# Sums and output parts of a pairwise-product kernel placed unit by unit, and folds made in place

### What does this kernel compute?

```python
# feat_emb: (2048, 32, 64); kernel: (64, 496, 64); W: (256, 496); b: (256,)
rows, cols = np.triu_indices(32, k=1)          # 496 pairs of fields
p = feat_emb[:, rows, :]
q = feat_emb[:, cols, :]
pij = jnp.einsum('bpe,dpe,bpd->bp', p, kernel, q)
y = pij @ W.T + b
```

### Which lines change?

Groups, units and jobs stay the same; what changes is where each job stands and where its data lie.

- `plan()` walks over the units in order and gives each at most one new job (a round or a part of y). A round of a quad group is due 11 units after the group's first unit, the rounds of an in group after 7; the parts of y are due at fixed units (`Y_DUE`, counted from the start of their own tile, so those from 124 on stand in the next tile). Two jobs are 3 units apart; where 3 or more wait, a round and a part of y may be 2 apart.
- The first half of a job's rows is issued before its unit, the second after the unit behind it. The row halves no longer alternate. A round waits for the one before it to end.
- The products go into two buffers, `firsts` (6 groups deep) and `seconds` (4 deep), and GpSimd adds the second into the first, in place of a third buffer. The rows of x and of the stationary operand are ordered by 16 instead of 32 to match.
- VectorE waits for its buffer per unit instead of per group. ScalarE saves a bank only when the part of y that reads its old contents has ended. The very last store of y goes over two queues.
- Paths for adds by DMA and for products by GpSimd are in the program, but their lists (`DMA_GROUPS`, `HALVED`, `POOL_UNITS`) are empty.

```diff
-PRODUCT_RING = 3
-FOLD_RING = 4
+FIRST_RING = 6
+SECOND_RING = 4
+DMA_RING = 4
...
-VISITS = {g + (2 if kind == "in" else 4 if g + 1 in IN_GROUP else 3): g for g, (kind, a, u) in enumerate(GROUPS)}
-VISITS = dict(sorted(VISITS.items()))
-
-Y_AT = {27: (0, 0), 28: (0, 1), 29: (0, 2), 34: (0, 3), 35: (1, 0), 36: (1, 1), 37: (1, 2), 38: (1, 3)}
-SUM_ORDER = list(VISITS.values())
...
+FIRST_DMA = (0, 0)
+DMA_GROUPS = ()
+HALVED = ()
+POOL_UNITS = ()
+LAG = {"pool": 11, "in": 7, "dma": 14, "halved": 16, "bank": 4}
+LATE = {"pool": 19, "in": 10, "dma": 20, "halved": 22, "y": 8}
+Y_DUE = {(0, 0): 109, (0, 1): 120, (0, 2): 137, (0, 3): 147, (1, 0): 158, (1, 1): 171, (1, 2): 201, (1, 3): 216}
+SPACING, CROWD = 3, 3
 LAST_UNFOLDED = (29, 30)
...
+def plan():
+    waiting, placed, rounds, last, before, free = [], {}, {}, -SPACING, None, 0
+    for now in range(7 * N):
+        t, at = divmod(now, N)
+        if at % GROUP == 0:
+            g = at // GROUP
+            kind = "in" if GROUPS[g][0] == "in" else "halved" if g in HALF_OF else "dma" if g in DMA_GROUPS else "pool"
+            due, late = now + LAG[kind], now + LATE[kind]
+            if kind == "in":
+                waiting += [(due, late, t, ("sum", g, 0)), (due, late + SPACING, t, ("sum", g, 1))]
+            elif kind != "halved":
+                waiting.append((due, late, t, ("sum", g, 0)))
+            elif HALF_OF[g]:
+                waiting.append((due, late, t, ("halved", *next(pair for pair in HALVED if g in pair))))
+        for (o, k), due in Y_DUE.items():
+            if now % N == due % N and now >= due:
+                waiting.append((now, now + LATE["y"], (now - due) // N, ("y", o, k)))
+        ready = [w for w in waiting if w[0] <= now and (w[3][0] == "y" or now >= free)
+                 and now - last >= (SPACING if (w[3][0] == "y") == (before == "y") or len(waiting) < CROWD else 2)]
+        if not ready:
+            continue
+        best = min(ready, key=lambda w: (w[1], w[2:]))
+        waiting.remove(best)
+        last, before, (_, _, of, item) = now, best[3][0], best
+        placed[of, item] = now - N * of
+        if item[0] == "y":
+            continue
+        done = rounds.setdefault(of, [])
+        done += item[1:] if item[0] == "halved" else item[1:2] if item[2] == 0 else ()
+        if (len(done) % BANK_GROUPS == 0 or len(done) == G) and (item[0] == "halved" or GROUPS[item[1]][0] != "in" or item[2] == 1):
+            free = now + LAG["bank"]
+    return dict(sorted((at, item) for (of, item), at in placed.items() if of == 4))
+SLOTS = plan()
+ROUNDS = [item[1:] if item[0] == "halved" else item[1:2] for item in SLOTS.values() if item[0] != "y"]
+SUM_ORDER = list(dict.fromkeys(g for groups in ROUNDS for g in groups))
+BANK_ENDS = [max(at for at, item in SLOTS.items() if item[0] != "y" and item[1] in SUM_ORDER[BANK_GROUPS * k:BANK_GROUPS * k + BANK_GROUPS])
+             for k in range(BANKS)]
+Y_ENDS = [max(at for at, item in SLOTS.items() if item[:2] == ("y", o)) for o in range(2)]
+LAST_Y = {107: 0, 111: 1, 121: 2}
+def tail(t, g):
+    return t == TILES - 1 and all(at >= N - 1 for at, item in SLOTS.items()
+                                  if item[0] != "y" and g in (item[1:] if item[0] == "halved" else item[1:2]))
...
+def how_folded(t, g):
+    if GROUPS[g][0] == "in" or t == TILES - 1 and g in LAST_UNFOLDED:
+        return None
+    return "dma" if g in DMA_GROUPS and not tail(t, g) and (t, g) > FIRST_DMA else "pool"
...
-        products = sb("products", [128, PRODUCT_RING, GROUP, 2, COLS])
-        folds = sb("folds", [128, FOLD_RING, 2, 2 * COLS])
+        firsts = sb("firsts", [128, FIRST_RING, 2, 2 * COLS])
+        seconds = sb("seconds", [128, SECOND_RING, 2, 2 * COLS])
...
+        def home(t, g, i):
+            at = G * t + g
+            return (firsts[:, at % FIRST_RING], seconds[:, at % SECOND_RING])[i % 2][:, i // 2, :]
+        def wait_home(eng, t, g, i):
+            before = G * t + g - (FIRST_RING, SECOND_RING)[i % 2]
+            if before >= 0:
+                if i % 2 and how_folded(*divmod(before, G)):
+                    wait_second_added(eng, *divmod(before, G))
+                else:
+                    eng.wait_ge(rounds_summed, summed(*divmod(before, G)))
...
+            def half_sums(t, g, c, h):
 
                 nonlocal rounds
-                if second:
+                if h == 0:
+                    if rounds:
+                        pe.wait_ge(rounds_summed, rounds)
+                    if c == 0:
+                        wait_bank(t, g)
+                    if how_folded(t, g):
+                        wait_second_added(pe, t, g)
+                    else:
+                        wait_products(pe, t, g)
+                    sum_rows(t, g, c, slice(0, 64), 0, True).then_inc(sums_half_done, 1)
+                    rounds += 1
+                else:
                     pe.wait_ge(sums_half_done, rounds)
-                elif c == 0:
-                    sum_wait(t, g)
-                mm = sum_rows(t, g, c, slice(64 * h, 64 * h + 64), 64 * h, not second)
-                if not second:
-                    mm.then_inc(sums_half_done, 1)
+                    sum_rows(t, g, c, slice(64, 128), 64, False).then_inc(rounds_summed, 1)
...
             rounds = parts = 0
+            open_halves = []
             for t in range(TILES):
                 for g in range(G):
                     wait_inputs(t, g)
-                    if (t, g) == (0, min(VISITS)):
-                        pe.wait_ge(consts_landed, 32)
-                    which = (t, VISITS[g]) if g in VISITS else (t - 1, VISITS.get(g + G))
-                    part = (t, *Y_AT[g]) if g in Y_AT else (t - 1, *Y_AT.get(g + G, ()))
-                    if which[0] < 0 or which[1] is None:
-                        two_units(t, g, 0, None, 0)
-                    else:
-                        two_units(t, g, 0, partial(half_sums, *which, 0), rounds % 2)
-                    if which[0] >= 0 and which[1] is not None and not folded(*which):
-                        two_units(t, g, 2, partial(half_sums, *which, 1), rounds % 2)
-                    elif part[0] >= 0 and len(part) == 3:
-                        two_units(t, g, 2, partial(half_y, *part), parts % 2)
-                    else:
-                        two_units(t, g, 2, None, 0)
-
+                    for i in range(GROUP):
+                        if (t, GROUP * g + i) == (0, min(SLOTS)):
+                            pe.wait_ge(consts_landed, 32)
+                        begun = beside(t, g, i)
+                        for what in begun[:1]:
+                            what(0)
+                        half_terms(t, g, i, 1, False)
+                        half_terms(t, g, i, 0, True)
+                        for what in open_halves:
+                            what(1)
+                        for what in begun[1:]:
+                            begun[0](1)
+                            what(0)
+                        open_halves = begun[-1:]
+
+            for what in open_halves:
+                what(1)
             last = TILES - 1
-            last_y = (y_ps[:, :], terms[(N * TILES - 3) % TERM_RING][:, 0, :])
-            sum_group(last, 28)
-            pe.wait_ge(products_ready, N * TILES - 2)
+            remaining = [g for g in SUM_ORDER if tail(last, g)]
+            for g in remaining[:-2]:
+                sum_group(last, g)
+            pe.wait_ge(products_ready, units_by(False, last, G - 1, 1))
             for k in range(BANKS - 1):
-                y_part(1, k, last_y[1])
-            sum_group(last, 29)
-            sum_group(last, 30)
+                y_part(1, k)
+            pe.wait_ge(y_parts_done, parts)
+            for k in range(BANKS - 1):
+                if k not in LAST_Y.values():
+                    y_part(0, k)
+            for g in remaining[-2:]:
+                sum_group(last, g)
             pe.wait_ge(sums_saved, BANKS * TILES)
             for o in range(2):
-                y_part(o, BANKS - 1, last_y[o]).then_inc(y_ready, 1)
+                y_part(o, BANKS - 1).then_inc(last_y_ready, 1)
...
-                for g, (kind, a, u) in enumerate(GROUPS):
-                    if kind == "quad" and a == u + 1:
-                        dve.wait_ge(quad_landed[u], 16 * (t + 1))
-                    if kind == "in":
-                        dve.wait_ge(in_landed, 16 * (3 * t + a + 1))
-                    before = G * t + g - PRODUCT_RING
-                    if before >= 0:
-                        if folded(*divmod(before, G)):
-                            dve.wait_ge(folds_ready, FOLD_AT[divmod(before, G)] + 1)
-                        else:
-                            dve.wait_ge(groups_summed, summed(*divmod(before, G)))
+                for g in range(G):
+                    wait_factor(dve, t, g)
                     for i in range(GROUP):
-                        n = N * t + GROUP * g + i
```

(138 more changed lines are left out.)

180 lines of the change are left out of this document (119 added, 61 removed).

### What did one profiled run look like?

How to read it: one execution, slowest core, us unless ns; L and a number is a source line. 1 busy time by engine, 2 the same in 40 slices (tenths; PEclk the granted TensorE clock), 3 DMA queues, 4 the chain that set the end, 5 groups by cost and what they waited for, 6 DMA issues and landing times.

```text
span 607.4 us, 22199 instructions
## 1 busy us (share of the span) xinstructions
PE 597.1 (98%) x10576; PEld 287.4 (47%) x10576; DVE 568.6 (94%) x496; ACT 16.2 (3%) x25; POOL 503.1 (83%) x114
## 2 busy tenths in 40 slices
PE   6999999999999999999999999999999999999997
PEld 1344444455455454445545545444445545444551
DVE  4999999999999999999999999999999899999982
ACT  0001000000000000000000000000000000000001
POOL 1979699889995979979999569996999677999680
PEclk9999999999999999999999999999999999999999
DMA  8994600163206150044310633006340245000000
GB/s 336 419 417 171 244 2 2 53 262 107 71 20 218 38 217 2 3 168 173 103 49 19 228 114 132 2 2 244 112 134 21 63 166 175 2 2 3 3 2 36
DMA packets 13482, 68.89 MB, mean 113 GB/s; under 512 B 1616, under 2 KB 1744, under 8 KB 11344
## 3 DMA queue, kind: packets, MB, share of 16 engines
q1 hardware_dynamic: 10368, 56.63, 25.8%
q10 hardware_dynamic: 3024, 10.84, 4.5%
HBM read 65.37 MB, written 2.10 MB: 111 GB/s over the span
## 4 chain that ended last, share of the span: by engine, by line
PE 98%; DMA 1%; ACT 1%; issue 0%; ACTq 0%
PE terms L247 78%; PE sums L277 16%; PE y_ps L315 4%; DMA k_sb<-in_k 1%; PE terms L344 0%; ACT L419 0%; ACT pair_sums L419 0%; PE y_ps L344 0%; ACT y_sb L423 0%; ACT products L423 0%; ACTq L425 0%; ACTq L422 0%; ACTq L418 0%
## 5 line engine op out<-in xcount | busy, mean ns | idle before, releaser
L247 PE MATMUL terms<-x_sb,k_sb 64*32 64x512 f32 x7936 | 588.0, 594 | 5.6 <-DMA k_sb<-in_k 5.4
L408 POOL TENSOR_TENSOR folds<-products 128x2048 f32<-128x2048 f32 x110 | 502.9, 4596 | 87.6 <-DVE products L398 86.8
L398 DVE TENSOR_TENSOR products<-terms,quad_x 128x1024 f32<-128x1024 f32 x448 | 514.5, 1215 | 26.2 <-PE terms L247 25.3
L247 PEld LDWEIGHTS terms<-x_sb,k_sb 64*32 64x32 f32 x7936 | 211.8, 106 | 234.0 <-issue 82.2
L277 PE MATMUL sums<-folds,sel_sb 64*32 64x512 f32 x1752 | 227.4, 589 | 0.5 <-ACT pair_sums L419 0.5
L277 PEld LDWEIGHTS sums<-folds,sel_sb 64*32 64x32 f32 x1752 | 55.9, 107 | 55.4 <-issue 29.8
L398 DVE TENSOR_TENSOR products<-terms,inner_x 128x1024 f32<-128x1024 f32 x48 | 55.5, 1217 | 1.6 <-PE terms L247 1.6
L315 PE MATMUL y_ps<-pair_sums,wt_sb 64*32 64x512 f32 x432 | 56.1, 589 | 0.0
L277 PE MATMUL sums<-products,sel_sb 64*32 64x512 f32 (+1 forms) x416 | 51.3, 589 | 0.0
L419 ACT COPY pair_sums<-sums 128x512 f32<-128x512 f32 x16 | 9.4, 586 | 451.9 <-PE sums L277 451.9
L277 PEld LDWEIGHTS sums<-products,sel_sb 64*32 64x32 f32 (+1 forms) x416 | 13.5, 107 | 12.4 <-issue 5.1
(11 more groups left out here) (1 smaller groups left out, 0.1 us busy)
## 6 DMA issues: line engine op xcount, KB each, us to landing
inner_x<-in_x_in SPq DMA_DIRECT2D x12, 2048.0 KB, 9.0
x_sb<-in_x SPq DMA_DIRECT2D x32, 512.0 KB, 9.2
quad_x<-in_x_quads SPq DMA_DIRECT2D x28, 512.0 KB, 4.0
k_sb<-in_k ACTq DMA_DIRECT2D x1, 1792.0 KB, 37.1
out_y<-y_sb ACTq DMA_DIRECT2D x7, 256.0 KB, 3.2
k_sb<-in_k ACTq DMA_DIRECT2D x1, 1536.0 KB, 30.7
k_sb<-in_k ACTq DMA_DIRECT2D x1, 1280.0 KB, 26.2
k_sb<-in_k ACTq DMA_DIRECT2D x4, 256.0 KB, 18.3
```

Source lines behind the costliest of these rows:

```text
L247: mm = pe.matmul(terms[n % TERM_RING][32 * q:32 * q + 32, h, :], k_sb[64 * h:64 * h + 64, at + 32 * q:at + 32 * q + 32], x_sb[64 * h:64 * ...
L398: nc.vector.tensor_tensor(products[:, (G * t + g) % PRODUCT_RING, i], terms[n % TERM_RING][:, :, :], xi, ALU.mult).then_inc(products_ready, 1)
L408: nc.gpsimd.tensor_tensor(folds[:, f % FOLD_RING], z[:, :, 0, :], z[:, :, 1, :], ALU.add).then_inc(folds_ready, 1)
```

### How fast was the old version?

| what | value |
|---|---|
| time, median of 3 runs | 608.73 us (608.7 to 608.84) |
| the profiled execution's own time | 609.27 us |
| its span in the trace | 607.4 us |
| PE (TensorE matmuls) busy | 597.1 us (98%), 10,576 matmul instructions |
| DVE (VectorE) busy | 568.6 us (94%), 496 products |
| POOL (GpSimd) busy | 503.1 us (83%), 110 folds |
| ACT (ScalarE) busy | 16.2 us (3%) |
| granted TensorE clock | 1.0 of full speed |

### What was predicted before the run?

VectorE and TensorE were each taken to bound their own groups; evenly placed jobs would win 24 us of VectorE's waits, less 5 us left over: 608.7 - 24 + 5 = 590 us, range 584 to 602.

### What happened to the run time?

The edit saved 1.8% of the run time.

The kernel after takes 597.61 us (median of 4 runs, 597.24 to 598.10) against 608.72 us (608.69 to 608.84): a ratio of 0.9818, 95% interval 0.9801 to 0.9835, 11.1 us less. The profiled execution took 597.24 us with a span of 595.4 us, against 609.27 us and 607.4 us before.

A forecast was written before the change was run, and what follows sets the result against it.

The forecast's parts named there:

- what bounds the kernel: Middle of the kernel: VectorE bounds groups with one job at 4.53 us, TensorE those with two at 5.1 us.
- 39 groups of the second kind: Some 39 groups have two jobs, 12 in groups and 27 with parts of y; 39 x (5.1 - 4.53) is 22 us.
- about 24 us to be won: VectorE's waits for TensorE after the start, 19.3 us, plus 0.08 us per broken overlap: 24 us, nearly all could go.
- folds in place do not matter: GpSimd's adds of the second products into the first: a fold takes 4.6 us as before.
- GpSimd keeps up: GpSimd, idle for 86.8 us before the change, still keeps up with the folds.
- The 11.5 us: Time that products plus fold need before a round, about 11.5 us.
- lag of 12.5 us: A round's lag of 11 units behind its group's first unit, some 12.5 us, against about 11.5 needed.
- 5 of the 24 us would be left: Of the 24 us of VectorE's losses, 5 us stay where jobs stand closer or at the bank changes.
- one job every three units: Balance between the engines: 4 x 0.86 = 3.4 us of TensorE for 3 x 1.133 = 3.4 us of VectorE.
- places where jobs stand closer: Spots in the new placement that, with the bank changes, were left 5 us of the 24 us.
- the tail: End of the kernel: its work is the same, so nothing was allowed for it or the start.
- The feared way to the other side: New waits stall TensorE 0.15 us at some 166 jobs, 25 us, giving about 610 us; slower by over 0.2%: 0.07.

### Why was the prediction right in its direction, and where its sum was short?

**The main cause.** The prediction gave 590 us, with a range of 584 to 602; the kernel took 597.6 us. TensorE's stream holds, between its units (one unit gives VectorE one product), side jobs: rounds of sums and parts of y. Before, some groups of four units had one side job and others two. The change brings them nearly evenly between the units, and begins each with the same half of the array's rows. VectorE, which multiplies each unit's result and can be only three PSUM buffers behind, no longer waits as long behind the crowded groups: its excess, the time by which the starts of its 496 products are further apart than 495 steps of 1.132 us, fell from 27.3 to 14.3 us. The fixed order of rows alone, in the old kernel, gave 606.1 us (0.9947 of the kernel before, 2.9 us). With the rest of the change in place too but the jobs in their old places, the kernel took 606.3 us (0.9948); with the planned places it takes 597.6 us (0.9818). So on top of the fixed order the places are worth 8 to 9 us.

**The places pay only with the fixed order of rows.** With the planned places and the opening half changing from job to job the kernel took 612.3 us, slower than the kernel before (1.0051). So the two parts of the gain cannot be priced apart: the places with the alternating order lose 3.3 us, the order alone wins 2.9 us, both together win 11.1. The new order of rows was known from the change, and the prediction gave it no price; this was its largest omission. That the omission did not turn the result is luck: with the old order the same places would have fallen outside the predicted range.

The account that the traces bear out is that each half of the rows works through its own half jobs, whatever the other does. With alternating halves one half gets the end of one job and the start of the next close together, and then none for long, so each half sees jobs crowded although the stream has them evenly spaced. With a fixed order each half sees one per gap. Counted in the programs, rows 0 to 63 have with the fixed order 2, 3 or 4 units between one side job and the next (6 in one case of 157); with the alternating order they have none or one in 38 cases of 156, and five or more in 49. The trace of the alternating kernel shows such a place: the closing half of a part of y and the opening half of a round, both on rows 64 to 127, fill 167.42 to 169.13 us with no unit between them, and VectorE's step there is 1.81 us. In the kernel after, where a round closes and a part of y opens, the two are on different halves and run side by side:

```profile
288.40 0.61 PE L429 MATMUL sums<-firsts,sel_sb 64*32 64x512 f32 x4
288.75 0.61 PE L494 MATMUL y_ps<-pair_sums,wt_sb 64*32 64x512 f32 x4
288.83 0.61 PE L429 MATMUL sums<-firsts,sel_sb 64*32 64x512 f32 x4
289.17 0.61 PE L494 MATMUL y_ps<-pair_sums,wt_sb 64*32 64x512 f32 x4
```

The Trainium skill ("TensorE: Matmul & The Clock Gate", section "The mechanism") states that tiles in different row groups overlap, and the trace agrees: these rows do. It also states that matmuls start and end strictly in program order, without reordering. Here the starts differ: in the program all eight instructions of the round's half stand ahead of those of the part of y, but its second four start at 288.83 us, after the first four of the part of y at 288.75. Matched by tile to the program's half jobs, with one queue for each half of the rows, 10,063 of the first 10,096 starts of this trace come when their queue is free; over both halves 587 of 1,262 half jobs make their last start after the next half job of the program has made its first.

That the order costs 14.7 us in the planned places is shown, and so is that this is not the new waits for the job before (without them 612.2 us). The account above is shown at one place and by the counts, not step by step. Laying half jobs of 0.859 us on the two halves in program order gave, before the runs, an estimated excess of 25 to 27 us for planned places and alternating order (measured 29.7), but about 20 us for the old places with fixed order (measured 23.8), so it gives the right direction and overrates the gain of the second case.

**Right: what bounds the kernel.** The prediction read two engines that each bound their own groups, VectorE at 4.53 us for a group with one side job and TensorE at 5.1 us for one with two, and 39 groups of the second kind. In the second tile of the trace before, 11 groups take 4.95 to 5.36 us, and the others at most 4.54; these 11 make all but 0.1 us of that tile's excess of 7.3 us. From its groups the prediction took about 24 us to be won; the full excess was 27.3 us.

**Right: folds in place do not matter.** A fold takes 4.599 us after and 4.596 before; the old places with the new folds and buffers gave the time of the old kernel with fixed rows (606.3 and 606.1 us). GpSimd keeps up, as predicted: no matmul or weight load of TensorE shows a wait for a fold in the trace after. The 11.5 us that the prediction set beside its lag of 12.5 us is not worked out there; four products and a fold are 4.53 + 4.6 = 9.1 us, and no row given gives the other 2.4.

**Wrong: that 5 of the 24 us would be left.** 14.3 us of excess were left. The step that failed is the rounding of the balance: one job every three units was taken as 3.4 us of TensorE for 3.4 us of VectorE. There are 42 jobs in 124 units, one per 2.95, and 166 x 0.859 = 142.6 us of TensorE per tile stand against 124 x 1.132 = 140.4 us of VectorE. That is 2.2 us a tile that no placement takes away. With all gaps but two made 3 units, the middle tiles lost 2.1 and 2.2 us; with TensorE's work then cut by 2.6 us a tile they lost 0.8 and 0.9 us. Over the three later tiles this floor is 6.6 us, a little under half of the 14.3 us.

**Wrong: the plan was taken to be as even as its rule sounds.** In the plan three units apart holds for two jobs of one kind; a round and a part of y may be two apart once three jobs are on its list, and they nearly always are. Fifteen of 42 gaps per tile are 2 units, which is 3 x 0.859 = 2.58 us of TensorE for 2.26 us of VectorE; the trace shows the steps of 1.43 us in place of 1.13 there. With even gaps the excess fell from 14.3 to 9.0 us and the time from 597.6 to 592.5 us. This was foreseen only as "places where jobs stand closer", within the 5 us.

**Small: the tail.** It was said to be unchanged and grew by 1.0 us, 10.9 to 12.0 us from the last product to the end. TensorE comes later to its closing jobs: its first closing round starts 1.5 us before the last product ends (581.92 against 583.41 us) and started 2.3 us before it (594.18 against 596.46 us). No run takes this apart.

The feared way to the other side, new waits that stall TensorE by 0.15 us a job, did not come. In the trace after, TensorE's rounds wait for the round before once, for 0.2 us; and with the alternating order, where such waits summed to 22.3 us, taking them out left the time as it was (612.3 and 612.2 us).

### What carries over to other kernels?

Where two engines are within a few per cent of each other, compare their totals for one period with the measured price of a job to three digits before giving a gain: the surplus of the busier one (here 142.6 against 140.4 us a tile) is a floor, and only what lies above it is won by spacing. When jobs are issued in halves to two parts of an array, judge their spacing on each part and not in the stream. And print the gaps that a scheduling rule really makes: one that counts jobs not yet due let 15 of 42 fall below its own distance, which cost 5 us.

### What did the runs show of the hardware that was not expected?

The order in which two halves of the array's rows are served is no matter of taste: with the same matmuls in the same places, opening always on the same half took 597.6 us and alternating 612.3 us, 2.5% apart, at a granted clock of 1.0 in both. And over the two halves matmuls do not start in program order: in the kernel after the second four instructions of a round's half start at 288.83 us, after the first four of a later job on the other half at 288.75.

A kernel can be bound by TensorE with next to no wait of VectorE for it in the profile: with even gaps VectorE shows 96% busy and a step of 1.16 us in place of 1.13 in every third, and only the count of matmuls, 2620 in 140 us at a full rate of 2608, tells that TensorE is at its limit. And a wait that sums to 22.3 us over 83 weight loads was worth nothing: with it cut to 7.7 us the time stayed at 612.2 us, and most of the idle time came back under "issue" (59.9 to 72.7 us).
